# First loads on one queue in the order of use, no idle products, and means of |w| through DRAM, in an attention and gate kernel on eight cores

## The chip, the cores and the metric

The kernel runs on all eight cores of one Trainium2 chip (trn2). Each core computes 1,024 of the 8,192 output rows and needs nothing from the others. The metric is device time in microseconds of the slowest core; lower is better.

## What is computed

```python
def reference(L0_attn_x, L0_attn_Wq, L0_attn_Wk, L0_attn_Wv, L0_attn_Wo, L0_ffn_weight, L0_ffn_bias):
    # x: (1, 8192, 2048), weights (2048, 2048), all float32
    xn = _layernorm(x, axis=-1)                      # eps 1e-5, no scale, no shift
    # attention: 16 heads of 128, q, k, v = xn @ W.T
    scores = jnp.einsum('bhsd,bhtd->bhst', q, k) * SCALE
    scores = SOFTCAP * jnp.tanh(scores / SOFTCAP)    # SOFTCAP 30
    allowed = (j <= i) & (i - j < WINDOW)            # WINDOW 1024
    p = jax.nn.softmax(scores, axis=-1)
    s = (p @ v) @ Wo.T
    # gate: a product with the signs of the weight, times the row's mean of |w|
    alpha = jnp.mean(jnp.abs(w), axis=1, keepdims=True)
    bw = jnp.where(w >= 0, 1.0, -1.0) * alpha
    g = _silu(xn @ bw.T + bias)
    return x + s * g
```

## The kernel before

A core loads a slab of 2,048 rows of x (its own 1,024 and the 1,024 ahead of them, which the window reaches), 16 tiles of 128 rows (x0 to x15). Five engines run programs written out by hand, tied by semaphores; nothing reorders them.

**The start.** SP (`prog_sync`) issues the 16 loads of x (line 173, 1 MB each) into a ring of six buffers, the seventh and later ones as buffers come free; behind them stand the first quarter of the bias (line 174) and the first 512 KB of the natural weight (`nat_load`, line 179). For each tile DVE takes the statistics (lines 549 to 554), POOL forms the reciprocal root (230), minus mean times that (232) and the normalised tile in bf16 (237). PE transposes it in 16 pieces (327) into PSUM, and ACT evicts these in two halves (483) into `xn_fm`. The weights of q, k and v come in eight groups of 256 columns; POOL issues their loads (line 221), which read f32 and write bf16 (2 MB read, 1 MB written). Wv of group 0 is issued once x0 has landed, Wk behind tile 1's normalisation, Wq behind tile 7's.

**Group 0.** PE runs 20 product tiles T0 to T19 in `block0`'s order, with the transposes of tiles 2 to 15 set between them (`follow0`): transposes 0 and 1, T0 (v, needs x0, x1 and Wv), transposes 2 and 3, T1 (v, needs x3 evicted), transpose 4, T2 (k, needs Wk), transpose 5, T3, transpose 6, T4, transpose 7, T5 and so on. Ahead of it and around the first two transposes PE multiplies a cleared tile with itself, 40, 16 and 4 times (`idle_run`, line 310); nobody reads the products.

**Groups 1 to 7.** A slot is one product tile of group g and then a piece of the attention of group g-1: scores (374, 377), tanh and exp on ACT (492, 498), masks on DVE (589, 594), values (389). SP transposes the result through a DMA (194).

**The gate.** Four blocks `ob` of 512 output columns. DVE has summed |w| of the natural weight row by row over the groups (567) and the two halves are added (643). To spread 512 means over all partitions, DVE scales the identity by four columns of the sums (`diagonals`, 572), PE multiplies by a matrix of 1/2048 (449, f32) and DVE copies the result (657); this is a slot of its own ahead of each block's eight product tiles (457). A product tile goes through DVE (times alpha, 671), POOL (bias, 278), ACT (tanh, 531) and DVE (649). The last group's 18 attention pieces run in the first 18 of these 36 slots. Then 32 output tiles (470).

PE may run two product tiles ahead of the eviction (`bank_free`).

Of the kernel before, what the change touches and what calls it, by code (L numbers as in the profile page):

```python
# [7 lines left out]
F32 = mybir.dt.float32  # L8
# [22 lines left out]
    "ident_ld", "const_ld", "half_set", "idle_set", "act_set", "x_st", "x_mv", "x_rstd", "x_nmr", "xn_done", "xtr_mm", "xev",  # L31
# [1 line left out]
    "pv_mm", "rc_done", "norm_done", "o_tr", "abs_row", "abs_sum", "diag_set", "sgn_done", "bias_half", "u_done",
# [2 lines left out]
SEM_RINGS = {"x_ld": NXB, "w_ld": NW, "bias_ld": 4, "nat_ld": 1, "xr_ld": NXR, "y_st": NY}


def build_nc():
# [263 lines left out]
    def prog_tensor(e):  # L303

        idle = q_fm[0][:, 0, 0:512]
        e.wait_ge(S["idle_set"], 1)

        def idle_run(n):
            for _ in range(n):
                e.matmul(o_ps[:, 0:2].rearrange("p a b -> p (a b)"), idle[:, 0:128], idle, start=True, stop=True)  # L310
# [163 lines left out]
    def prog_scalar(e):  # L474
# [58 lines left out]
        for ob in range(4):  # L533
            for i in range(9):

                if i >= 2:
                    gate(8 * ob + i - 2)
                elif i == 0 and ob >= 1:
                    gate(8 * ob - 1)
                if 9 * ob + i < 18:  # L540
                    group(7, 9 * ob + i)
        gate(31)

    def prog_vector(e):
        e.memset(q_fm[0][:, 0, 0:512], 0.0).then_inc(S["idle_set"], 1)
# [23 lines left out]

        def diagonals(ob):  # L570
            for j in range(4):
                m = e.tensor_scalar(diag[:, j], ident[:], asum[:, 0, 4 * ob + j:4 * ob + j + 1], None, ALU.mult)
            m.then_inc(S["diag_set"], 1)
# [40 lines left out]
        for g in range(1, NG):  # L614
            p = g % 2
            for t in range(20):
# [13 lines left out]
                if g == 7 and t == 18:  # L630
                    e.wait_ge(S["abs_sum"], 1)

                    e.wait_ge(S["s_mm"], 18 * 7)
                    diagonals(0)
# [17 lines left out]
        for ob in range(4):  # L652
            T = T_ffn(ob, 0)
            e.wait_ge(S["proj_mm"], T + 1)
            if ob >= 1:
                e.wait_ge(S["ev_dve"], T - 20)
            e.tensor_copy(alpha_b[:], pr_ps[:, T % 2]).then_inc(S["ev_dve"], 1)
            if ob >= 1:
                gate(8 * ob - 1)
            attention(7, 9 * ob)  # L660
            if ob < 3:
                diagonals(ob + 1)
# [87 lines left out]
```

## Time and profile before

| | |
|---|---|
| median of 3 runs | 964.37 us (962.49 to 1105.06) |
| the profiled execution | 963.08 us, span of its slowest core (core 6) 961.5 us |
| spans of the eight cores | 959.3 to 961.5 us |
| busy, core 6 | PE 937.8, DVE 352.6, ACT 355.0, POOL 117.7 us |
| DMA | 98.75 MB, mean 103 GB/s |

The span runs from a core's first instruction to its last; 1.6 us of the execution lie outside it. All times below are us from the span's start.

### The profile page before, as it was taken

The page shows a single profiled execution, that of the slowest core. Times are in us where ns is not written, and L with a number is a line of the kernel's source. Part 1 is how long each engine was busy: PE and PEld are TensorE (multiplying, and loading weights), DVE is VectorE, ACT ScalarE, POOL GpSimd, SP SyncE. Part 2 cuts the span into 40 slices and gives each one's busy share as a digit, 9 for nine tenths or more (in the row PEclk, how much of TensorE's full clock was granted, in tenths as well). Part 3 has the DMA queues.
Part 4 walks back from the last instruction along what each step waited for, and adds up shares of the span by engine and source line. Part 5 has one row for each costly group of instructions (what it writes and reads, how often), then busy time and mean ns, then how long its engine had stood idle before and what let it go on. Part 6 is the DMA issues. An engine that isn't in the chain of part 4 may idle for free.

```text
span 961.5 us, 16307 instructions; the slowest of 8 cores (959.3 to 961.5 us)
## 1 busy us (share of the span) xinstructions
PE 937.8 (98%) x6384; PEld 577.9 (60%) x6492; DVE 352.6 (37%) x750; ACT 355.0 (37%) x374; POOL 117.7 (12%) x129
## 2 busy tenths in 40 slices
PE   7899999999999999999999999999999999999998
PEld 3566548755864785586578558656855554444443
DVE  3662023233332322333233333333335575443333
ACT  2355154534434443444444244435436651100000
POOL 4473000000000000000000000000003344420000
PEclk9799999999999999999999999999999999999999
DMA  9996084352334325143441615333042517559972
GB/s 236 301 292 131 1 153 78 59 107 50 73 72 94 73 51 121 49 73 72 94 72 34 118 49 93 72 77 68 6 83 56 94 24 163 88 96 225 226 210 77
DMA packets 40523, 98.75 MB, mean 103 GB/s; under 512 B 20224, under 2 KB 20480, under 8 KB 33280
## 3 DMA queue, kind: packets, MB, share of 16 engines
q0 software_dynamic: 5760, 41.95, 27.0%
q1 hardware_dynamic: 34112, 55.59, 21.0%
q8 instruction: 53, 0.87, 0.4%
q10 hardware_dynamic: 576, 0.17, 0.1%
q14 instruction: 22, 0.18, 0.1%
HBM read 127.05 MB, written 8.39 MB: 141 GB/s over the span
## 4 chain that ended last, share of the span: by engine, by line
PE 94%; DMA 2%; issue 1%; DVE 1%; ACT 1%; POOL 0%; SPq 0%; DVEq 0%; ACTq 0%; POOLq 0%
PE pr_ps L345 23%; PE pr_ps L335 23%; PE pr_ps L354 11%; PE pr_ps L470 11%; PE pr_ps L457 11%; PE o_ps L389 7%; PE s_ps L374 5%; DMA xbuf<-xs 2%; PE s_ps L377 1%; PE s_ps L327 1%; ACT xn_fm L483 0%; PE pr_ps L449 0%; DVE stats L549 0%; POOL xn_tm L237 0%; DVE om L685 0%
## 5 line engine op out<-in xcount | busy, mean ns | idle before, releaser
L492 ACT ACTIVATE s_ps<-s_ps 128x1024 f32<-128x1024 f32 x144 | 145.2, 1008 | 346.6 <-PE s_ps L374 193.9
L345 PE MATMUL pr_ps<-wring,xn_fm 128*128 128x256 bf16 x2048 | 238.4, 276 | 6.8 <-ACT xn_fm L483 3.6
L335 PE MATMUL pr_ps<-xn_fm,wring 128*128 128x512 bf16 x992 | 227.5, 379 | 1.7
L345 PEld LDWEIGHTS pr_ps<-wring,xn_fm 128*128 128x128 bf16 x2048 | 201.8, 99 | 39.4 <-issue 7.5
L335 PEld LDWEIGHTS pr_ps<-xn_fm,wring 128*128 128x128 bf16 x1024 | 99.2, 98 | 111.6
L498 ACT ACTIVATE ebuf<-s_ps 128x1024 bf16<-128x1024 f32 x144 | 147.5, 1025 | 21.2 <-ACT s_ps L492 0.8
L354 PE MATMUL pr_ps<-xn_fm,wring 128*128 128x512 bf16 x496 | 113.4, 379 | 0.8
L457 PE MATMUL pr_ps<-wring,xn_fm 128*128 128x512 bf16 x498 | 112.4, 379 | 0.9
L470 PE MATMUL pr_ps<-wring,o_fm 128*128 128x512 bf16 x501 | 110.1, 379 | 0.6
L621 DVE CAST k_fm<-pr_ps 128x512 bf16<-128x512 f32 x56 | 38.7, 692 | 181.3 <-PE pr_ps L335 181.3
L624 DVE CAST v_aug<-pr_ps 128x512 bf16<-128x512 f32 x56 | 38.7, 692 | 144.9 <-PE pr_ps L345 144.9
L470 PEld LDWEIGHTS pr_ps<-wring,o_fm 128*128 128x128 bf16 x512 | 50.1, 98 | 60.4
L457 PEld LDWEIGHTS pr_ps<-wring,xn_fm 128*128 128x128 bf16 x512 | 49.7, 98 | 58.1 <-issue 0.3
L354 PEld LDWEIGHTS pr_ps<-xn_fm,wring 128*128 128x128 bf16 x512 | 49.6, 98 | 57.8
L374 PE MATMUL s_ps<-q_fm,k_fm 128*128 128x512 bf16 (+3 forms) x254 | 72.9, 339 | 1.4
L389 PEld LDWEIGHTS o_ps<-v_aug,ebuf 128*128 128x128 bf16 x1152 | 67.9, 97 | 7.6 <-issue 1.4
L389 PE MATMUL o_ps<-v_aug,ebuf 128*128 128x129 bf16 x1152 | 70.6, 219 | 1.1 <-DVE ebuf L594 0.7
L549 DVE BATCH_NORM_STATS2 stats<-xbuf 128x6 f32<-128x512 f32 x64 | 39.6, 681 | 26.9 <-DMA xbuf<-xs 26.8
L685 DVE TENSOR_TENSOR om<-pr_ps,xn_fm 128x512 f32<-128x512 f32 x32 | 22.1, 692 | 60.5 <-PE pr_ps L470 60.5
L628 DVE CAST q_fm<-pr_ps 128x512 bf16<-128x512 f32 x28 | 19.4, 692 | 66.2 <-PE pr_ps L354 66.2
L278 POOL TENSOR_TENSOR ubuf<-ubuf,bias_sb 128x512 f32<-128x512 f32 x24 | 36.3, 1512 | 56.5 <-DVE ubuf L671 54.6
L671 DVE TENSOR_TENSOR ubuf<-pr_ps,alpha_b 128x512 f32<-128x512 f32 x32 | 22.1, 691 | 51.9 <-PE pr_ps L457 51.6
(48 smaller groups left out, 457.1 us busy)
## 6 DMA issues: line engine op xcount, KB each, us to landing
xbuf<-xs SPq DMA_DIRECT2D x16, 1024.0 KB, 17.2
nat<-wfr SPq DMA_DIRECT2D x32, 512.0 KB, 6.8
wring<-wv POOLq DMA_DIRECT2D x8, 1024.0 KB, 10.7
wring<-wk POOLq DMA_DIRECT2D x8, 1024.0 KB, 11.0
wring<-wq POOLq DMA_DIRECT2D x8, 1024.0 KB, 11.7
wring<-wf POOLq DMA_DIRECT2D x8, 1024.0 KB, 10.4
wring<-wo POOLq DMA_DIRECT2D x8, 1024.0 KB, 14.5
xr<-xs SPq DMA_DIRECT2D x32, 256.0 KB, 11.6
```

The lines of the kernel that those rows point to most:

```text
L335: m = e.matmul(pr_ps[:, T % 2], w[:, dk, oc * 128:oc * 128 + 128], xn_fm[:, dk, nb * 512:nb * 512 + 512], start=(dk == 0), stop=(dk == 15))
L345: m = e.matmul(pr_ps[:, T % 2, c * 256:c * 256 + 256], xn_fm[:, dk, rows:rows + 128], w[:, dk], start=(dk == 0), stop=(dk == 15))
L354: m = e.matmul(pr_ps[:, T % 2], w[:, dk, oc * 128:oc * 128 + 128], xn_fm[:, dk, 1024 + nb * 512:1024 + nb * 512 + 512], start=(dk == 0), s ...
L374: m = e.matmul(bank[:, 0:cut], k_fm[p][:, h, (kc + s) * 128:(kc + s + 1) * 128], q_fm[p][:, h, q0:q0 + cut], start=True, stop=True)
L389: m = e.matmul(o_ps[:, j, 0:129], ebuf[:, 9 * qB + slot_of(c), j * 128:j * 128 + 128], v_aug[p][:, 4 * qB + c, h, 0:129], start=(c == j), ...
L457: m = e.matmul(pr_ps[:, T % 2], xn_fm[:, dk, 1024 + tc * 128:1024 + tc * 128 + 128], w_half(w_f(ob, dk // 8))[:, dk % 8], start=(dk == 0), ...
L470: m = e.matmul(pr_ps[:, T % 2], o_fm[:, dk, tc * 128:tc * 128 + 128], w_half(w_o(ob, dk // 8))[:, dk % 8], start=(dk == 0), stop=(dk == 15))
L492: e.activation(s_ps[:, b:b + 2], s_ps[:, b:b + 2], AF.Tanh, scale=float(SCALE / CAP)).then_inc(S["tanh_done"], 1)
L498: e.activation(ebuf[:, 2 * k:2 * k + 2], s_ps[:, b:b + 2], AF.Exp, scale=float(CAP)).then_inc(S["exp_done"], 1)
L549: m = e.bn_stats(stats[:, t % 2, 6 * c:6 * c + 6], xbuf[t % NXB][:, 512 * c:512 * c + 512])
L621: m = e.tensor_copy(k_fm[p][:, oc, nb * 512:nb * 512 + 512], pr_ps[:, T % 2])
L624: m = e.tensor_copy(v_aug[p][:, 2 * j:2 * j + 2, :, 0:128], pr_ps[:, T % 2].rearrange("p (c h d) -> p c h d", c=2, h=2))
```

## The change

**The queue.** The 16 loads of x leave SP and go to POOL. It issues x0, x1, Wv, x2, x3, Wk, x4, x5 back to back before its first computation, then x(t+6) behind tile t's normalisation, and Wq behind tile 1's instead of tile 7's. SP then begins with the bias quarter and the first piece of the natural weight.

**The normalisation.** POOL's minus-mean step goes; DVE forms minus the mean, and POOL normalises in two halves, each with its own signal, so that PE may transpose the first half while the second is made.

**No products of zeros.** The 60 idle products go.

**The means.** The natural weight is read with partition p holding rows 16p to 16p+15 (a piece takes every sixteenth row). DVE scales the sums, SP stores them to DRAM (64 bytes a partition) and reads them back as four broadcasts of 512 values. Diagonals, f32 products and copies go, so the gate has 32 slots instead of 36, and the 18 attention pieces lie in 18 slots that all hold a product tile.

On POOL, at the start of the program, before (`xbuf_43` to `xbuf_48` are the six buffers of x):

```order
5 L223 MEMSET mhalf 128x1
6 L221 DMA wring<-wv 128x4096
7 L230 TENSOR_TENSOR mv<-mv,mhalf 128x1
8 L232 TENSOR_SCALAR mv<-mv 128x1
9 L237 TENSOR_SCALAR xn_tm<-xbuf_43,mv 128x2048
10 L230 TENSOR_TENSOR mv<-mv,mhalf 128x1
11 L232 TENSOR_SCALAR mv<-mv 128x1
12 L237 TENSOR_SCALAR xn_tm<-xbuf_44,mv 128x2048
13 L221 DMA wring<-wk 128x4096
```

and after:

```order
6 L235 DMA xbuf_43<-xs 128x2048
7 L235 DMA xbuf_44<-xs 128x2048
8 L230 DMA wring<-wv 128x4096
9 L235 DMA xbuf_45<-xs 128x2048
10 L235 DMA xbuf_46<-xs 128x2048
11 L230 DMA wring<-wk 128x4096
12 L235 DMA xbuf_47<-xs 128x2048
13 L235 DMA xbuf_48<-xs 128x2048
14 L248 TENSOR_TENSOR mv<-mv,mhalf 128x1 [waits half_set,x_mv]
15 L254 TENSOR_SCALAR xn_tm<-xbuf_43,mv 128x1024 [waits x_rstd]
16 L254 TENSOR_SCALAR xn_tm<-xbuf_43,mv 128x1024
17 L235 DMA xbuf_43<-xs 128x2048 [waits xn_done]
```

Eight loads now stand ahead of the first root, Wk ahead of x4, and every tile brings one more issue.

On PE, in the gate, around the second block's alpha slot, before:

```order
489 L457 MATMUL pr_ps<-wring,xn_fm 128x512 x16
490 L374 MATMUL s_ps<-q_fm,k_fm 128x512 x2
491 L449 MATMUL pr_ps<-diag,meanm 128x128 x4
492 L374 MATMUL s_ps<-q_fm,k_fm 128x128
493 L377 MATMUL s_ps<-q_fm,k_fm 128x384
494 L374 MATMUL s_ps<-q_fm,k_fm 128x256
495 L377 MATMUL s_ps<-q_fm,k_fm 128x256
496 L457 MATMUL pr_ps<-wring,xn_fm 128x512 x16
```

and after:

```order
485 L456 MATMUL pr_ps<-wring,xn_fm 128x512 x16
486 L383 MATMUL s_ps<-q_fm,k_fm 128x512 x2
487 L456 MATMUL pr_ps<-wring,xn_fm 128x512 x16
488 L383 MATMUL s_ps<-q_fm,k_fm 128x128
489 L386 MATMUL s_ps<-q_fm,k_fm 128x384
490 L383 MATMUL s_ps<-q_fm,k_fm 128x256
491 L386 MATMUL s_ps<-q_fm,k_fm 128x256
492 L456 MATMUL pr_ps<-wring,xn_fm 128x512 x16
```

The four f32 products are gone, and the scores that stood behind them stand behind a product tile.

```diff
@@ prog_sync
-        for t in range(16):
-            if t >= NXB:
-                e.wait_ge(S["xn_done"], t - NXB + 1)
-            e.dma_start(out=xbuf[t % NXB][:], in_=xs[x_row(t):x_row(t) + 128, :]).then_inc(R["x_ld"][t % NXB], 16)
         e.dma_start(out=bias0[:], in_=biasb[:, 0:512]).then_inc(R["bias_ld"][0], 16)
+        def alpha_load(ob):
+            row = means[32 * ob:32 * ob + 32].rearrange("p b -> (p b)")
+            e.dma_start(out=alpha[ob][:], in_=row.partition_broadcast(128)).then_inc(R["alpha_ld"][ob], 16)
...
-            e.dma_start(out=nat[:], in_=wfr[(k // 2) * 128:(k // 2) * 128 + 128,
-                                           (k % 2) * 1024:(k % 2) * 1024 + 1024]).then_inc(R["nat_ld"][0], 16)
+            e.dma_start(out=nat[:], in_=wfr.rearrange("(p b) d -> b p d", b=16)[
+                k // 2, :, (k % 2) * 1024:(k % 2) * 1024 + 1024]).then_inc(R["nat_ld"][0], 16)
...
+            if U == 26:
+
+                e.wait_ge(S["mean_set"], 1)
+                e.dma_start(out=means, in_=asum[:, 1]).then_inc(S["mean_st"], 16)
+                e.wait_ge(S["mean_st"], 16)
+                alpha_load(0)
             if U == 27:
 
+                for ob in range(1, 4):
+                    alpha_load(ob)
@@ prog_gpsimd
-        e.wait_ge(R["x_ld"][0], 16)
+        def x_load(t):
+            e.dma_start(out=xbuf[t % NXB][:], in_=xs[x_row(t):x_row(t) + 128, :]).then_inc(R["x_ld"][t % NXB], 16)
+
+        x_load(0)
+        x_load(1)
         load(w_v(0), wv[0])
+        x_load(2)
+        x_load(3)
+        load(w_k(0), wk[0])
+        x_load(4)
+        x_load(5)
...
-            e.tensor_scalar(mv[:, t, 4:5], mv[:, t, 0:1], mv[:, t, 3:4], -1.0, ALU.mult, ALU.mult).then_inc(
-                S["x_nmr"], 1)
-            e.wait_ge(S["x_nmr"], t + 1)
             if t >= NXT:
                 e.wait_ge(S["xtr_mm"], 2 * (t - NXT + 1))
-            e.tensor_scalar(xn_tm[:, t % NXT], xbuf[t % NXB][:], mv[:, t, 3:4], mv[:, t, 4:5],
-                            ALU.mult, ALU.add).then_inc(S["xn_done"], 1)
+            for half in range(2):
+                c = slice(1024 * half, 1024 * half + 1024)
+                e.tensor_scalar(xn_tm[:, t % NXT, c], xbuf[t % NXB][:, c], mv[:, t, 4:5], mv[:, t, 3:4],
+                                ALU.add, ALU.mult).then_inc(S["xn_done"], 1)
+            if t + NXB < 16:
+                e.wait_ge(S["xn_done"], 2 * (t + 1))
+                x_load(t + NXB)
             if t == 1:
-                load(w_k(0), wk[0])
-            if t == 7:
                 load(w_q(0), wq[0])
@@ prog_tensor
-        idle_run(40)
...
         x_transpose(0)
-        idle_run(16)
         x_transpose(1)
-        idle_run(4)
...
         for ob in range(4):
-            T = T_ffn(ob, 0)
-            bank_free(T)
-            e.wait_ge(S["diag_set"], ob + 1)
-            for j in range(4):
-                m = e.matmul(pr_ps[:, T % 2, j * 128:j * 128 + 128], meanm[:], diag[:, j], start=True, stop=True)
-            m.then_inc(S["proj_mm"], 1)
-            attention(7, 9 * ob)
             e.wait_ge(S["sgn_done"], 2 * (ob + 1))
             for tc in range(8):
-                T = T_ffn(ob, 1 + tc)
+                T = T_ffn(ob, tc)
@@ prog_vector
+            e.tensor_scalar(mv[:, t, 4:5], mv[:, t, 0:1], -1.0, None, ALU.mult)
             e.tensor_scalar(mv[:, t, 5:6], mv[:, t, 1:2], EPS, None, ALU.add).then_inc(S["x_mv"], 1)
```

## Rows read from the trace of the kernel before

**Rows 1.** The page: the chain that ended last, share of the span by engine

```profile
PE 94%; DMA 2%; issue 1%; DVE 1%; ACT 1%; POOL 0%; SPq 0%; DVEq 0%; ACTq 0%; POOLq 0%
```

**Rows 2.** Waits of PE, core 6, 0 to 100 us: total, times, longest

```profile
PE s_ps L327 <- POOL xn_tm L237: 3.9, 2, 2.9
```

**Rows 3.** Timeline, core 6: start, duration, instructions merged, idle before and its releaser

```profile
1.06 57.24 SPq L173 DMA_DIRECT2D xbuf<-xs  x16
...
7.86 2.47 DVE L549 BATCH_NORM_STATS2 stats<-xbuf 128x6 f32<-128x512 f32 x4 [6.14 <-DMA xbuf<-xs]
8.38 0.68 POOL L221 DMA_DIRECT2D wring<-wv  x1 [7.22 <-DMA xbuf<-xs]
...
23.97 5.32 PE L345 MATMUL pr_ps<-wring,xn_fm 128*128 128x256 bf16 x32 [3.20 <-DMA wring<-wv]
...
34.03 2.47 DVE L549 BATCH_NORM_STATS2 stats<-xbuf 128x6 f32<-128x512 f32 x4 [4.57 <-DMA xbuf<-xs]
...
35.84 6.53 PE L345 MATMUL pr_ps<-wring,xn_fm 128*128 128x256 bf16 x32 [1.72 <-ACT xn_fm L483]
...
43.32 3.40 PE L335 MATMUL pr_ps<-xn_fm,wring 128*128 128x512 bf16 x15
```

**Rows 4.** All cores: core 3's span and mean granted clock

```profile
core 3: 961.0 us, clock 0.997
```

**Rows 5.** Timeline, core 3, the fifth tile of x until T2

```profile
34.98 2.47 DVE L549 BATCH_NORM_STATS2 stats<-xbuf 128x6 f32<-128x512 f32 x4 [4.25 <-DMA xbuf<-xs]
...
37.11 3.65 PE L345 MATMUL pr_ps<-wring,xn_fm 128*128 128x256 bf16 x32 [1.72 <-ACT xn_fm L483]
...
42.64 1.67 PE L335 MATMUL pr_ps<-xn_fm,wring 128*128 128x512 bf16 x7
```

**Rows 6.** Busy by stretch, core 6: PE, PEld, DVE, ACT, POOL, PEclk, DMA share, GB/s

```profile
0.00:17.00 17.00, 14.06 (x63) 6.19 (x65) 6.65 (x14) 3.27 (x4) 6.00 (x12) 1.00 0.88 244
...
25.00:35.00 10.00, 6.24 (x57) 4.91 (x55) 3.86 (x8) 3.65 (x5) 2.87 (x3) 0.84 1.00 258
35.00:42.00 7.00, 6.16 (x31) 4.45 (x32) 5.91 (x13) 0.70 (x1) 3.63 (x5) 0.52 1.00 330
```

**Rows 7.** DMA issues, 118 to 150 us: KB each, us from issue to landing

```profile
wring<-wq POOLq DMA_DIRECT2D x1, 1024.0 KB, 10.4
wring<-wk POOLq DMA_DIRECT2D x1, 1024.0 KB, 17.3
wring<-wv POOLq DMA_DIRECT2D x1, 1024.0 KB, 23.4
```

**Rows 8.** Timeline, core 6, POOL in the middle of the normalisation

```profile
45.02 0.26 POOL L232 TENSOR_SCALAR mv<-mv 128x1 f32<-128x1 f32 x1 [0.18 <-POOL mv L230]
45.51 2.05 POOL L237 TENSOR_SCALAR xn_tm<-xbuf,mv 128x2048 bf16<-128x2048 f32 x1 [0.23 <-POOL mv L232]
...
48.75 2.05 POOL L237 TENSOR_SCALAR xn_tm<-xbuf,mv 128x2048 bf16<-128x2048 f32 x1 [0.23 <-POOL mv L232]
```

**Rows 9.** Timeline, core 6, PE around the third alpha slot

```profile
785.94 1.05 PE L449 MATMUL pr_ps<-diag,meanm 128*128 128x128 f32 x8
786.84 3.62 PE L457 MATMUL pr_ps<-wring,xn_fm 128*128 128x512 bf16 x15
791.18 1.01 PE L389 MATMUL o_ps<-v_aug,ebuf 128*128 128x129 bf16 x15 [0.73 <-DVE ebuf L594]
```

**Rows 10.** The natural weight: landing time, one issue, the sum that reads it

```profile
nat<-wfr SPq DMA_DIRECT2D x16, 512.0 KB, 6.4
...
149.51 0.51 SPq L179 DMA_DIRECT2D nat<-wfr  x1
...
159.87 1.22 DVE L567 TENSOR_REDUCE asum<-nat 128x1 f32<-128x1024 f32 x1
```

**Rows 11.** Timeline, core 6: SP's transposes behind group 7's last values; the first alpha products

```profile
699.55 17.98 SPq L194 DMA_TRANSPOSE o_fm<-o_nm  x2
...
714.90 1.11 PE L449 MATMUL pr_ps<-diag,meanm 128*128 128x128 f32 x8
```

More of the change, by code:

```diff
@@ L30 @@
 SEMS = (
[L31 removed]
+    "ident_ld", "const_ld", "half_set", "idle_set", "act_set", "x_st", "x_mv", "x_rstd", "xn_done", "xtr_mm", "xev",
     "ones_set", "proj_mm", "ev_act", "ev_dve", "s_mm", "tanh_done", "exp_done", "mask_done",
[L33 removed]
+    "pv_mm", "rc_done", "norm_done", "o_tr", "abs_row", "abs_sum", "mean_set", "mean_st", "sgn_done", "bias_half", "u_done",
     "th_done", "z_done", "out_done",
 )
[L36 removed]
+SEM_RINGS = {"x_ld": NXB, "w_ld": NW, "bias_ld": 4, "nat_ld": 1, "alpha_ld": 4, "xr_ld": NXR, "y_st": NY}
 def build_nc():
@@ L48, in build_nc @@
     wfr = nc.dram_tensor("wfr", [D, D], F32, kind="ExternalInput").ap()
+    means = nc.dram_tensor("means", [128, 16], F32, kind="Internal").ap()
     biasb = nc.dram_tensor("biasb", [128, D], F32, kind="ExternalInput").ap()
@@ L86, in build_nc @@
     bias_sb = nc.alloc_sbuf_tensor_at("bias_sb", [128, 3, 512], F32, offset=at(k_fm[0]))
-    diag = nc.alloc_sbuf_tensor_at("diag", [128, 4, 128], F32, offset=at(k_fm[0]) + 6144)
+    alpha_at = [at(alpha_b), at(k_fm[0]) + 6144, at(q_fm[0]), at(q_fm[0]) + 2048]
+    alpha = [nc.alloc_sbuf_tensor_at(f"alpha{i}", [128, 512], F32, offset=alpha_at[i]) for i in range(4)]
     ubuf = nc.alloc_sbuf_tensor_at("ubuf", [128, 2, 512], F32, offset=at(v_aug[0]))
@@ L112, in T_ffn @@
     def T_ffn(ob, i):
-        return 160 + 9 * ob + i
+        return 160 + 8 * ob + i
     def T_out(n):
-        return 196 + n
+        return 192 + n
     def block0(T):
@@ L276, in prog_gpsimd @@
                 n = 8 * ob + tc
-                e.wait_ge(S["ev_dve"], T_ffn(ob, 1 + tc) - 19)
+                e.wait_ge(S["ev_dve"], T_ffn(ob, tc) - 19)
                 e.tensor_tensor(ubuf[:, n % 2], ubuf[:, n % 2], bias_of(ob), ALU.add).then_inc(S["u_done"], 1)
@@ L282, in prog_gpsimd @@
                         S["bias_half"], 1)
-            e.wait_ge(S["proj_mm"], T_ffn(ob, 8) + 1)
+            e.wait_ge(S["proj_mm"], T_ffn(ob, 7) + 1)
             if ob == 0:
@@ L303, in prog_tensor @@
     def prog_tensor(e):
[L305 to L310, printed above, removed]
-        idle_run(40)
         e.wait_ge(S["ident_ld"], 16)
@@ L325, in x_transpose @@
             for half in range(2):
+                e.wait_ge(S["xn_done"], 2 * t + half + 1)
                 for dk in range(8 * half, 8 * half + 8):
@@ L459, in prog_tensor @@
                 m.then_inc(S["proj_mm"], 1)
-                attention(7, 9 * ob + 1 + tc)
+                attention(7, 8 * ob + tc)
         e.wait_ge(S["o_tr"], 16 * 32)
@@ L520, in prog_scalar @@
                     e.dma_start(out=tri[:], in_=trih).then_inc(S["const_ld"], 16)
-                    e.dma_start(out=meanm[:], in_=meanh).then_inc(S["const_ld"], 16)
                     e.dma_start(out=vcol_sb[:], in_=vcol).then_inc(S["const_ld"], 16)
@@ L533, in prog_scalar @@
         for ob in range(4):
[L534 to L541, printed above, removed]
+            for i in range(8):
+                if 8 * ob + i >= 1:
+                    gate(8 * ob + i - 1)
+                if 8 * ob + i < 18:
+                    group(7, 8 * ob + i)
         gate(31)
     def prog_vector(e):
-        e.memset(q_fm[0][:, 0, 0:512], 0.0).then_inc(S["idle_set"], 1)
+        e.memset(q_fm[0][:, 0, 0:1], 0.0).then_inc(S["idle_set"], 1)
         for t in range(16):
@@ L553, in prog_vector @@
             e.wait_ge(S["x_st"], 2 * t + 2)
+            e.tensor_scalar(mv[:, t, 4:5], mv[:, t, 0:1], -1.0, None, ALU.mult)
             e.tensor_scalar(mv[:, t, 5:6], mv[:, t, 1:2], EPS, None, ALU.add).then_inc(S["x_mv"], 1)
-        e.wait_ge(S["const_ld"], 16 * 3)
+        e.wait_ge(S["const_ld"], 16 * 2)
         for h in range(2):
             e.tensor_copy(v_aug[0][:, :, h, 128:129], vcol_sb[:])
-        e.wait_ge(S["xn_done"], 16)
+        e.wait_ge(S["xn_done"], 32)
         for h in range(2):
@@ L568, in abs_rows @@
                             apply_absolute_value=True).then_inc(S["abs_row"], 1)
[L570 to L573, printed above, removed]
         def signs(ob, half):
@@ L629, in prog_vector @@
                 m.then_inc(S["ev_dve"], 1)
[L630 to L634, printed above, removed]
                 attention(g - 1, t)
@@ L643, in prog_vector @@
                         e.tensor_tensor(asum[:, 0], asum[:, 0], asum[:, 1], ALU.add).then_inc(S["abs_sum"], 1)
+                        e.wait_ge(S["abs_sum"], 1)
+                        e.tensor_scalar(asum[:, 1], asum[:, 0], 1.0 / D, 0.0, ALU.mult, ALU.add).then_inc(
+                            S["mean_set"], 1)
                     elif t in (10, 11):
@@ L652, in prog_vector @@
         for ob in range(4):
[L653 to L662, printed above, removed]
+            e.wait_ge(R["alpha_ld"][ob], 16)
             for tc in range(8):
                 n = 8 * ob + tc
-                T = T_ffn(ob, 1 + tc)
+                T = T_ffn(ob, tc)
                 e.wait_ge(S["proj_mm"], T + 1)
-                if tc == 0:
-                    e.wait_ge(S["ev_dve"], T - 20)
                 if n >= 2:
                     e.wait_ge(S["z_done"], n - 1)
-                e.tensor_tensor(ubuf[:, n % 2], pr_ps[:, T % 2], alpha_b[:], ALU.mult).then_inc(S["ev_dve"], 1)
-                attention(7, 9 * ob + 1 + tc)
-                if tc >= 1:
+                e.tensor_tensor(ubuf[:, n % 2], pr_ps[:, T % 2], alpha[ob][:], ALU.mult).then_inc(S["ev_dve"], 1)
+                attention(7, 8 * ob + tc)
+                if n >= 1:
                     gate(n - 1)
@@ L724, in _prep_in_maps @@
     ident = np.eye(128, dtype=ml_dtypes.bfloat16)
-    meanm = np.full((128, 128), 1.0 / 2048.0, dtype=np.float32)
     in_maps = []
@@ L738, in _prep_in_maps @@
             "xs": xsc, "wq": wq_b, "wk": wk_b, "wv": wv_b, "wf": wf_b, "wo": wo_b,
-    "wfr": wfr, "biasb": biasb, "vcol": vc, "trih": tri, "identh": ident, "meanh": meanm,
+    "wfr": wfr, "biasb": biasb, "vcol": vc, "trih": tri, "identh": ident,
         })
```

4 lines of the change are left out of this document (removed).

## The prediction

> **What bounds the kernel now.** I read the chain that ended last first. PE holds 94% of it and the DMA 2% [rows 1]: nearly the whole span is PE working without a gap, so only two things count, PE's own instructions and the stretch in which PE still waits for first data. The timeline of core 6 shows that stretch. Statistics of x0 begin at 7.86, T0 starts at 23.97 after a wait for Wv, T1 at 35.84 and T2 at 43.32 [rows 3]; from T2 on PE runs from tile to tile. Its other waits up to 100 us end on the normalised tile, 3.9 us in two waits [rows 2]. The DMA engines are busy all the time from 25 to 42 us (share 1.00 twice, 258 and 330 GB/s) [rows 6], so the start is the time in which x0 to x4, Wv and Wk come in, followed by one normalisation.
>
> Which transfer ends last must be read on two cores. On core 6 T1 took 6.53 us [rows 3], at a granted clock of 0.52, which is the 1.2 GHz level [rows 6]; there PE itself was the last. On core 3 T1 took 3.65 us, PE then waited, and T2 started at 42.64, 7.66 us after the statistics of x4 began at 34.98 [rows 5]. With that chain core 6 could have had T2 at 34.03 + 7.66 = 41.7. So x4's landing is the bound that both share, and T1's clock is a second one close behind. From T2 to the end of the span core 6 needs 961.5 - 43.32 = 918.2 us, core 3 961.0 - 42.64 = 918.4 [rows 3 to 5]. I carry T2 to the end with 918.4.
>
> **The loads.** Before and after, the same seven transfers (x0 to x4, Wv, Wk) must be in before T2; the order among them changes when T0 starts, but not when the last of them lands. What changes is the head. Before, SP issues x0 at 1.06 and its statistics begin 6.8 us later [rows 3]; 1.05 MB at 244 GB/s [rows 6] are 4.3 us, so 2.5 us lie around the data. On POOL's queue a weight landed 10.4 us after its issue; two more issued about 0.6 us behind each other came at 17.3 and 23.4 us from theirs, so their landings lie 7.5 and 6.7 us apart (17.3 - 10.4 + 0.6 and 23.4 - 17.3 + 0.6), 7.0 to 7.1 in the mean; that is a weight's data, and 3.4 us lie around it [rows 7]. In the crowded start Wv took 23.97 - 8.38 = 15.6 us [rows 3], of which 7 are its own and about 3.2 those of the x packets that alternate with it; that leaves 5.4. So POOL's queue starts 0.9 (3.4 - 2.5) to 2.9 (5.4 - 2.5) us later than SP's. In this gap SP's queue moves what now stands first on it, 0.79 MB of bias and natural weight, 3.2 us at 244 GB/s; if POOL's queue starts early, these bytes share the engines with x0, and the shift tends to 3.2 all the same. On the other side, x5 no longer runs ahead of Wk's end, worth up to a microsecond or two. I take a shift of 2.0 us for x4's landing, with 0 and 3.2 as ends.
>
> The Trainium skill (DMA: Bandwidth & Descriptors, Specifications) gives a first byte after about 1 us on the gpsimd path and 0.6 us on the other. By it the shift would be 0.4 us, and the sum below 1.6 us lower; the 15.6 us of Wv speak against so small a difference.
>
> **The normalisation.** POOL's minus-mean step goes: from its start to the start of the normalisation are 45.51 - 45.02 = 0.49 us [rows 8]. DVE gains one 128x1 instruction (0.1 us in the chain) and the second half adds an issue (0.1). Net -0.3. POOL's period per tile is 48.75 - 45.51 = 3.24 us [rows 8]; less 0.5, plus an issue of 0.68 [rows 3] and 0.2 for the second half and the wait, it is about 3.6. PE takes a tile every 4.3 us (the product 3.4 [rows 3], the 16 transposes 0.9), so POOL stays hidden; without that cover it would be 0.4 us a tile. Wq now stands ahead of x8. With x4 at 36.0, x5 to x7 take 3.2 us each (330 GB/s [rows 6]), Wq 7 and x8 3.2: statistics of x8 at 55.8, its transposes possible at about 62.3. PE wants them 18.6 us behind T2, at 62.9. Hidden by about half a microsecond; if Wq or x run slower by 10%, 1 us shows.
>
> **T2 after.** Core 3: 42.64 + 2.0 - 0.3 = 44.3. Core 6, freed of its late T1: 41.7 + 1.7 = 43.4. Spans before the gate's gain: 962.7 and 961.8.
>
> **The idle products.** The 60 products lie in time in which PE waited, so taking them out saves nothing. They do feed the clock. T0 moves to about 19 to 20 us (x0, x1 and Wv are 3.3 + 3.3 + 6.6 of data behind 5 to 6 us) and will run at the lower level, hidden, since T1 waits for x3. T1 starts near 36 to 37 (x3 lands about 1 us later than before, as all of Wv and none of Wk is ahead of it) and takes 6.5 us as on core 6, until 43: still not past x4's bound. I put this at 0; the ends are 0 and, if T2 also runs at the lower level, 3.4 us (its time doubles).
>
> **The gate.** An alpha slot costs PE 786.84 - 785.94 = 0.90 us of products [rows 9]; four of them are 3.6. In the shortened slot the masks came late and PE waited 0.73 for them [rows 9]; now a product tile lies there. Together -4.3. DVE loses copies and diagonals. Where block 1's seventh tile now meets masks and a sign pass in one slot DVE has about 5.5 us of work against 3.9 on PE; two PSUM banks hide that. The means: SP's transposes of group 7 stand at 699.55, the store follows, and alpha of block 0 is wanted by the first eviction some 4 us behind 714.90 [rows 11], so 19 us cover a store, a wait and one load, and nothing else waits on SP meanwhile. Cost 0.
>
> The natural weight: issued at 149.51, read at 159.87 [rows 10], so 10.4 us against a landing of 6.4 [rows 10]: 4 us of slack, and DVE may be about 4 us late more before PE's banks are full. The Trainium skill (the same page, Latency and other measured facts) tells that copies whose rows lie 512 KiB apart run at 207 GB/s and at 4 MiB at 103; the new piece steps by 128 KiB. If halved, the 2.2 us of data become 4.3, within the slack.
>
> **The sum.** Slowest core 962.7 - 4.3 = 958.4 against 961.5, so -3.1. The profiled execution of 963.08 becomes 960.0; the 963.08 lies 1.3 below the median of the runs shown and 0.6 above the fastest, so I leave the number as it is.
>
> **The rivals.**
> (1) *The order wins at the head as well.* POOL's queue starts after its lower bound, or x5's share counts in full: T2 of the slowest core falls to about 41.7, bounded by T1. Then 41.7 + 918.4 - 4.3 = 955.8, with the 1.6 outside the span 957.4. For it: the single weight's 3.4 us. Against: Wv's 15.6.
> (2) *Slower: the clock.* Without the idle products PE comes to T1 cold, stands still for x4 and meets T2 and T3 at the lower level: T1 shows what that does, 6.53 against 3.65 [rows 3, 5]. Each such tile costs 3.4, two cost 6.8: 960.0 + 6.8 = 966.8. It decides from the first such tile on, since its 3.4 are more than the gain of 3.1. Against it: the granted level rose within T1's 6.5 us on core 6, and on core 3 a pause of some microseconds ahead of T2 cost nothing.
> (3) *A feed breaks.* POOL cannot hold eight loads in its queue and blocks ahead of the first root, or the strided natural weight at several times its 6.4 us stops DVE 32 times: 1 us beyond the banks each is 32 us, 990 us.
> (4) *The change does not do what it says:* SP's 0.79 MB and POOL's queue interleave, so that x0 is not first. It is the shift's upper end, 961.2, and lies within the forecast.
>
> **How the numbers follow.** Forecast (960.0, with 4 in it) 0.55; rival 1 0.25; rival 2 0.17; rival 3 0.03. Adding to 960.0 the shift's ends (-2.0, +1.2), 1 for x8 and 3.4 for one cold tile, and less for rival 1, the range is 956 to 967. Two per cent are 19 us, about what a measurement can tell from no change; no saving of that size is in sight (0.01), a loss only by rival 3 (0.03), so 0.96 for within 2%.
>
> **What would show it.** After: T0 near 19 to 20; statistics of x4 on all cores near 35 to 37.5, later than the 34 of before; T1 at about 6.5 us; T2 near 43.5 to 44.5; T2 to the end near 914.1; no wait of PE in the gate; no wait of DVE for the natural weight. It is wrong if x4's statistics begin before 34 (rival 1), if products after T1 last 0.43 us each (rival 2), or if T2-to-end is not shorter by 4 to 5.

## The result and the profile after

| | before | after |
|---|---|---|
| median | 964.1 us (8 runs) | 960.67 us (8 runs) |
| ratio to before, 95% interval | | 0.9972 [0.9962, 0.9982] |
| profiled: span of the slowest core | 961.5 | 959.1 |

The change saves 0.28%, clear of noise and far below 2%. The forecast was 960.0. Some executions of every kernel, two of the eight before, run several per cent longer because the cores of one die show a lower granted clock; the ratios and the mean spans below leave these out.

The waits of PE, core 6 after, from 0 to 100 us and then from 100 to 960 us (us in total, times, longest):

```profile
PE s_ps L336 <- POOL xn_tm L254: 23.6, 7, 17.8
PE pr_ps L354 <- ACT xn_fm L482: 4.4, 3, 1.9
...
PE pr_ps L456 <- DVE wring L571: 0.5, 1, 0.5
```

The wait for Wv ahead of T0 is gone; PE now waits for normalised tiles, 17.8 us of it before its first instruction. The timeline of core 6 after, whose rows answer to [rows 3]:

```profile
12.42 2.47 DVE L545 BATCH_NORM_STATS2 stats<-xbuf 128x6 f32<-128x512 f32 x4 [11.22 <-DMA xbuf<-xs]
...
25.55 5.35 PE L354 MATMUL pr_ps<-wring,xn_fm 128*128 128x256 bf16 x32 [1.25 <-ACT xn_fm L482]
...
37.40 2.47 DVE L545 BATCH_NORM_STATS2 stats<-xbuf 128x6 f32<-128x512 f32 x4 [5.71 <-DMA xbuf<-xs]
...
38.18 5.84 PE L354 MATMUL pr_ps<-wring,xn_fm 128*128 128x256 bf16 x32 [1.25 <-ACT xn_fm L482]
...
44.97 3.40 PE L344 MATMUL pr_ps<-xn_fm,wring 128*128 128x512 bf16 x15
```

x0's statistics begin 4.6 us later than before, x4's 3.4 us, T2 starts 1.65 us later. From T2 to the end core 6 takes 959.1 - 44.97 = 914.1 us instead of 918.2. On this core the start loses and the gate gains; of the 1.65 us before T2 the experiments below say how much is more than the spread of single executions.

POOL on core 3 after, beside [rows 8]:

```profile
48.57 0.58 POOL L235 DMA_DIRECT2D xbuf<-xs  x1 [0.56 <-POOL xn_tm L254]
49.18 0.57 POOL L248 TENSOR_TENSOR mv<-mv,mhalf 128x1 f32<-128x1 f32 x1
49.99 2.37 POOL L254 TENSOR_SCALAR xn_tm<-xbuf,mv 128x1024 bf16<-128x1024 f32 x2 [0.24 <-POOL mv L248]
52.91 0.58 POOL L235 DMA_DIRECT2D xbuf<-xs  x1 [0.56 <-POOL xn_tm L254]
```

Its period is 52.91 - 48.57 = 4.34 us: two halves 2.37, then 0.56 in which it waits for its own result before it may reuse the buffer, 0.58 for the issue, 0.57 for the root and 0.24 in which it waits for the root. PE takes a tile every 4.35.

The one new wait in the gate, core 6 after, in order of time (all eight cores have it, 0.5 us each):

```profile
812.30 0.69 DVE L650 TENSOR_TENSOR ubuf<-pr_ps,alpha 128x512 f32<-128x512 f32 x1 [2.16 <-PE pr_ps L456]
812.90 0.68 DVE L639 SCALAR_TENSOR_TENSOR xn_fm<-tbuf,ubuf 128x512 bf16<-128x512 f32 x1
...
813.50 2.29 DVE L571 TENSOR_SCALAR wring<-wring 128x4096 bf16<-128x4096 bf16 x1
...
816.05 2.32 PE L456 MATMUL pr_ps<-wring,xn_fm 128*128 128x512 bf16 x10 [0.47 <-DVE wring L571]
```

DVE's sign pass for the last block begins behind the seventh tile's eviction and ends at 815.79; the block's first product needs it and starts at 816.05, with only the eighth tile in between. Before, the alpha slot lay between as well. The DMA issues of after (KB each, median us to landing):

```profile
nat<-wfr SPq DMA_DIRECT2D x32, 512.0 KB, 4.8
xbuf<-xs POOLq DMA_DIRECT2D x16, 1024.0 KB, 19.5
```

### The profile page after: what moved, and what is told of

Read it like the earlier page. It is cut to its first block, busy times and chain, and to the rows that moved or that the text cites. A ratio compares the mean times of both kernels' runs of the same rounds, so it can differ in the third digit from the quotient of the medians.

```text
span 959.1 us, 16109 instructions; the slowest of 8 cores (957.1 to 959.1 us)
## 1 busy us (share of the span) xinstructions
PE 920.3 (96%) x6294; PEld 568.7 (59%) x6400; DVE 345.1 (36%) x747; ACT 354.9 (37%) x374; POOL 127.5 (13%) x145
## 4 chain that ended last, share of the span: by engine, by line
PE 94%; DMA 2%; issue 1%; POOL 1%; DVE 1%; ACT 0%; DVEq 0%; POOLq 0%; ACTq 0%
PE pr_ps L354 23%; PE pr_ps L344 23%; PE pr_ps L469 11%; PE pr_ps L363 11%; PE pr_ps L456 11%; PE o_ps L398 7%; PE s_ps L383 5%; DMA xbuf<-xs 2%; PE s_ps L336 1%; PE s_ps L386 1%; POOL xn_tm L254 0%; DVE stats L545 0%; ACT xn_fm L482 0%; DVE wring L571 0%; POOL xbuf L235 0%
## 5 line engine op out<-in xcount | busy, mean ns | idle before, releaser
L354 PEld LDWEIGHTS pr_ps<-wring,xn_fm 128*128 128x128 bf16 x2048 | 201.3, 99 | 36.7 <-issue 5.0
L497 ACT ACTIVATE ebuf<-s_ps 128x1024 bf16<-128x1024 f32 x144 | 147.3, 1023 | 21.5 <-ACT s_ps L491 1.3
L650 DVE TENSOR_TENSOR ubuf<-pr_ps,alpha 128x512 f32<-128x512 f32 x32 | 22.1, 692 | 59.0 <-PE pr_ps L456 58.9
## 6 DMA issues: line engine op xcount, KB each, us to landing
wring<-wv POOLq DMA_DIRECT2D x8, 1024.0 KB, 10.3
```

Source lines behind the costliest of these rows:

```text
L354: m = e.matmul(pr_ps[:, T % 2, c * 256:c * 256 + 256], xn_fm[:, dk, rows:rows + 128], w[:, dk], start=(dk == 0), stop=(dk == 15))
L497: e.activation(ebuf[:, 2 * k:2 * k + 2], s_ps[:, b:b + 2], AF.Exp, scale=float(CAP)).then_inc(S["exp_done"], 1)
```

## The experiments

Every time is compared through its ratio to the kernel before on the same chip, as the experiments ran on several chips. Means over the eight cores of each profiled execution, us from the span's start (start of the statistics of x0, x1 and x4; start of T0; duration of T1; start of T2; span minus T2), worked out from the timelines:

| kernel | x0 | x1 | x4 | T0 | T1 lasts | T2 | T2 to end | time | ratio |
|---|---|---|---|---|---|---|---|---|---|
| before | 8.5 | 11.7 | 34.1 | 25.0 | 5.1 | 42.0 | 918.5 | 964.1 | 1 |
| after | 11.6 | 14.8 | 36.5 | 24.7 | 5.9 | 43.8 | 914.2 | 960.67 | 0.9972 |
| e1 gate only | 8.2 | 11.8 | 35.1 | 25.9 | 4.9 | 43.0 | 914.3 | 960.13 | 0.9955 |
| e2 start only | 11.6 | 14.7 | 36.3 | 24.7 | 5.8 | 43.6 | 918.6 | 964.62 | 0.9999 |
| e3 idle back | 11.8 | 15.0 | 37.5 | 27.1 | 5.5 | 44.6 | 914.2 | 961.42 | 0.9969 |
| e4 held | 8.9 | 12.3 | 35.5 | 22.0 | 5.7 | 42.8 | 914.7 | 959.96 | 0.9949 |
| e5 x0, x1 on SP | 8.2 | 18.0 | 34.4 | 26.9 | 5.1 | 43.0 | 914.5 | 960.43 | 0.9960 |
| e6 e5 + idle | 8.5 | 18.1 | 34.7 | 26.9 | 4.1 | 41.8 | 914.7 | 959.30 | 0.9951 |
| e7 one piece | 11.7 | 15.0 | 36.7 | 25.2 | 5.4 | 44.0 | 914.3 | 960.93 | 0.9968 |
| e8 rows as before | 11.3 | 14.4 | 35.7 | 24.4 | 5.5 | 43.0 | 914.8 | 960.37 (1 run) | |
| e9 e4, Wq late | 8.7 | 12.2 | 34.9 | 21.8 | 5.8 | 42.2 | 914.7 | 959.56 | 0.9954 |
| e10 e9, x0 on SP | 8.4 | 11.8 | 34.5 | 21.5 | 5.7 | 41.8 | 915.1 | 959.14 | 0.9950 |
| e11 e10 + idle | 8.6 | 12.0 | 34.7 | 22.5 | 5.4 | 41.9 | 915.1 | 959.18 | 0.9950 |
| e12 e10, x6 on from SP | 8.5 | 11.9 | 35.9 | 20.8 | 5.8 | 43.1 | 918.1 | 963.97 | 0.9996 |

The 95% intervals reach 0.001 to 0.0019 to each side. Two executions with the same start differ by 0.8 us in mean T2 (after, e8) and by 1.0 (before, e1), so a difference of T2 below 1 us between two single profiles says little. T2 to the end holds the store of the last tile, which ends from 3.5 to 4.5 us behind the start of DVE's last instruction. Counted only from T2 to that instruction the means are 914.75 before and 914.8 in e2; 910.6 in after, e1, e3, e5, e7 and e8; 910.8 in e4, 910.9 in e6, 911.0 in e9, 911.3 in e10 and e11, and 914.1 in e12.

Every execution also has the spans of its eight cores, and their mean is a finer measure of the whole than one profile. Against before on the same chip it moved by -3.9 us in e1, +0.85 in e2, -2.5 in e3, -4.1 in e4, -3.7 in e5, -4.4 in e6, -2.6 in e7, -4.05 in e9, -4.2 in e10, -4.25 in e11 and -0.3 in e12; from one execution of a kernel to another it varies by 0.05 to 0.4 us (standard deviation). For the changed kernel itself the spans of before on its chip are known from one execution only.

**e1, e2: the two parts alone.** e1 is the changed kernel with the start of before: SP's loads as below, POOL's program, the idle products and the normalisation as they were.

```diff
+        for t in range(16):
+            if t >= NXB:
+                e.wait_ge(S["xn_done"], t - NXB + 1)
+            e.dma_start(out=xbuf[t % NXB][:], in_=xs[x_row(t):x_row(t) + 128, :]).then_inc(R["x_ld"][t % NXB], 16)
...
-        x_load(0)
-        x_load(1)
```

> Only the gate's part of the change (means through DRAM, 32 slots), the start as in the kernel before (loads of x on SP, Wv behind x0, idle products, one-piece normalisation). Theory: the changed kernel's -3.4 us is -4.3 from the gate and about +1 from the start; then T2 stays at 41 to 43.5 us, T2 to the end is 914.2, the slowest span 957.2 and the ratio to before about 0.9955, which is faster than the changed kernel by about 1 us. Rival: the start gains something too and the gate less; then this kernel is slower than the changed one (961 to 962 us).

e2 is the reverse, the changed start with the old gate.

> Only the start's part of the change (all first loads on POOL's queue, halves, no idle products), the gate as before. Theory: statistics of x4 at 35.3 to 37.4 us and T2 at 43 to 45 as in the changed kernel, T2 to the end 918.4, slowest span 963.3, ratio to before 1.001 to 1.002. Rival (the start gains): ratio below 0.999.

The gate alone came out by the theory, at 0.9955 [0.9942, 0.9968]. The start alone is at 0.9999 [0.999, 1.0009], between the theory's 1.001 to 1.002 and the rival's less than 0.999, so its ratio bears out neither. T2 to the end is 914.3 and 918.6. In the time of the slowest core the start as a whole has no effect that the runs can tell from none, and T2 alone (43.6 and 43.8 with it, 42.0 and 43.0 without) is within the spread of the profiles. The mean span is not: 961.4 us before (16 executions) against 962.2 in e2 (10 executions, same chip). So the changed start costs the mean core 0.85 us; the slowest core is only 0.1 longer (962.94 against 962.85 in the mean), as the cores of e2 end closer together. The gate alone takes 3.9 us off the mean core.

**e3: the clock.** `idle_run` of 40, 16 and 4 put back into the changed kernel.

> The changed kernel with the 60 idle products put back. Theory (x4's landing is the bound on most cores, the low clock level in T0 and T1 is hidden): T1 falls below 6 us on some cores, T2 moves by 0 to -1 us on the cores where T1's end stood last (cores 0 and 6), the time changes by 0 to -1 us. Rival (the clock costs the start): T2 falls by 2 us or more on all cores and the time by 2 us or more.

Core 3 of e3:

```profile
27.30 3.65 PE L363 MATMUL pr_ps<-wring,xn_fm 128*128 128x256 bf16 x32 [0.85 <-ACT xn_fm L493]
...
37.82 6.24 PE L363 MATMUL pr_ps<-wring,xn_fm 128*128 128x256 bf16 x32 [1.25 <-ACT xn_fm L493]
```

T0 runs at the higher level on all cores (3.65) but later, as it stands behind the products; T1 comes after a pause and is slow all the same. T2 did not come earlier. That it came 0.8 later goes with x4 landing 0.9 later in this execution, which the idle products do not explain. The rival falls: the ratio is 0.9969 against 0.9972.

**e4: the bytes ahead of x0.**

```diff
+        e.wait_ge(S["xn_done"], 28)
         e.dma_start(out=bias0[:], in_=biasb[:, 0:512]).then_inc(R["bias_ld"][0], 16)
```

> The changed kernel with SP's bias quarter and first piece of the natural weight held back until x is nearly all normalised. Theory of the bytes ahead: those 0.79 MB are 3.2 us of data in front of x0, so statistics of x0 move from 11-12 to about 8.5-9.5 and of x4 by -2 to -3, T2 by up to -2 until T1 bounds it, time -1.5 to -2.5 us. Theory of the late queue: POOL's queue delivers its first data late by itself, statistics of x0 and x4 move by less than 1 us, and the time by less than 1 us.

x0's statistics move from 11.6 to 8.9, as the theory of the bytes ahead says. In this one profile x4's move by 1.0 and T2 by 1.0, half of what it says; the mean span, 1.6 us below e3 on the same chip, and the ratio (0.9949 against 0.9972, intervals that overlap) agree with its 1.5 to 2.5 us. So POOL's queue is hardly late by itself; most of x0's delay comes with the 0.79 MB beside it. Core 6 of e4:

```profile
1.60 1.23 POOL L236 DMA_DIRECT2D xbuf<-xs  x2 [0.44 <-issue]
...
9.43 2.47 DVE L546 BATCH_NORM_STATS2 stats<-xbuf 128x6 f32<-128x512 f32 x4 [8.22 <-DMA xbuf<-xs]
```

POOL issues x0 at 1.60, where SP issued it at 1.06 [rows 3]. From issue to statistics are 8.9 - 1.6 = 7.3 us in the mean of e4's cores, and 8.5 - 1.06 = 7.4 before. On one core PE now waited for x8 and T2 to the end rose, core 3 to 915.96:

```profile
61.82 0.61 PE L337 MATMUL s_ps<-ident,xn_tm 128*128 128x128 bf16 x8 [0.52 <-POOL xn_tm L255]
62.99 0.61 PE L337 MATMUL s_ps<-ident,xn_tm 128*128 128x128 bf16 x8 [0.57 <-POOL xn_tm L255]
```

These are x8's transposes; Wq stands ahead of it in the queue. On the other cores the small rise of T2 to the end is that of the last store.

**e5, e6: x0 and x1 on SP.** With e4's edit, SP issues the two and POOL no longer does:

```diff
+        for t in range(2):
+            e.dma_start(out=xbuf[t][:], in_=xs[x_row(t):x_row(t) + 128, :]).then_inc(R["x0_ld"][t], 16)
...
-        x_load(0)
-        x_load(1)
```

> As e4 (bias and natural weight held back), and x0 and x1 on SP's queue again, issued first; all else in the order of use on POOL's queue, whose head is then Wv. Theory of the late queue: SP's queue fills the time before POOL's delivers, so x0's statistics begin near 8, x4's near 33 to 34 (34 before), T2 near 41 to 42 on all cores (43 to 45 in the changed kernel), time -2 to -3 us against the changed kernel, about 958. Rival (the order or the bytes ahead decide, not the queue's head): no change against e4.

> As e5, with the idle products back. With x4 landing early T1 becomes the bound, so the clock counts now. Theory: T1 takes 3.65 to 6 us instead of 5.3 to 6.5, T2 earlier by 0 to 1.5 us than in e5 where T1 stood last, time 0 to -1 us. Rival (the clock is hidden still): same T2 as e5.

x4 came earlier (34.4) but x1 much later. Core 3 of e5:

```profile
1.06 0.89 SPq L172 DMA_DIRECT2D xbuf<-xs  x2
...
1.59 0.69 POOL L233 DMA_DIRECT2D wring<-wv  x1 [0.43 <-issue]
...
8.61 2.47 DVE L549 BATCH_NORM_STATS2 stats<-xbuf 128x6 f32<-128x512 f32 x4 [7.42 <-DMA xbuf<-xs]
...
18.88 2.47 DVE L549 BATCH_NORM_STATS2 stats<-xbuf 128x6 f32<-128x512 f32 x4 [7.09 <-DMA xbuf<-xs]
...
27.70 5.99 PE L355 MATMUL pr_ps<-wring,xn_fm 128*128 128x256 bf16 x32 [1.25 <-ACT xn_fm L483]
...
38.17 5.32 PE L355 MATMUL pr_ps<-wring,xn_fm 128*128 128x256 bf16 x32 [2.70 <-ACT xn_fm L483]
```

Wv was issued on the other queue just behind x1, and x1's statistics began 10.3 us behind x0's (9.8 in the mean). In e10, where x1 stands ahead of Wv on POOL's queue, it is 3.5: the two orders show what sharing the DMA engines costs x1. T0 became late, T1 the last to end, and T2 gained 0.8 us against the changed kernel instead of the 2 of the theory, which so missed; the time was 960.43 where about 958 was expected. Here the clock counts: with the idle products back (e6) T1 lasts 4.1 us in the mean instead of 5.1, T2 comes at 41.8, 1.2 earlier, and the mean span falls by 0.7.

**e7: one piece.** Normalisation of 2,048 columns in one instruction.

> The changed kernel with the normalisation in one piece. Theory: POOL's step takes 2.05 instead of 2.37 us but PE's transposes begin only at its end; from x4's statistics to T2 7.2 to 7.7 us instead of 7.1, so T2 later by 0.1 to 0.6 and the time same within 0.6 us. Rival (the halves matter for the pace of POOL): POOL's period falls from 4.3 to 4.0 us and the time falls.

On core 3 x4's statistics began at 37.89 and T2 at 45.09, 7.20 us; after with halves 7.1, before 7.66. So most of the gain comes without the halves, which add 0.1. POOL's period fell to 4.0, with no effect on the time.

**e8: rows of the natural weight as before.**

> The changed kernel with the natural weight read in 128 adjacent rows a piece, as before, instead of every sixteenth row; the stored means then belong to other columns, nothing else differs. Theory (the step of 128 KiB between rows costs nothing): median from issue to landing 4.8 us in both. Rival: contiguous rows land in 4 us or less; or the 6.8 us of before return, which would make the stepped rows the faster form.

```profile
nat<-wfr SPq DMA_DIRECT2D x32, 512.0 KB, 6.5
```

This kernel's gate multiplies by the means of other rows, so it serves for the landing time alone. The median is 6.5 us with adjacent rows against 4.8 with every sixteenth, on the slowest core of each. The median varies from core to core: over all cores of all runs it is 3.9 to 7.3 us with every sixteenth row (88 cores, middle 4.7) and 4.9 to 7.3 with adjacent rows (24 cores of before, e2 and e8, middle 6.55). So the stepped form is not slower here, and mostly faster, as the second rival says; that the rows' distance is the cause, and not what else was on the DMA engines, is not shown.

**e9 to e11: Wq later, x0 alone on SP.** e9 is e4 with `load(w_q(0), wq[0])` at `t == 5` instead of 1; e10 adds x0 on SP (x1 stays on POOL); e11 adds the idle products.

> e4 with Wq issued behind tile 5's normalisation instead of tile 1's, so that x8 to x11 stand ahead of it. Theory (in e4 x8 lands too late for an earlier T2, and PE waits for its normalisation between T5 and T7): statistics of x8 move from about 55.5 to 48 to 50, T2 to the end comes back from 914.2 to 916.0 to 914.1 to 914.3 on all cores, T2 as in e4 (42 to 43.5), time -0.5 to -1 us against e4. Rival (T2 to the end varies for another cause): no change of it.

> As e9, and x0 alone on SP's queue, x1 first on POOL's. Theory: in e5 x1 on SP shared packets with Wv on POOL and landed at 18; with one transfer only on SP x0 lands near 7.5 to 8.5 before POOL's queue delivers, x1 near 11 to 12, T0 at 21 to 22.5, statistics of x4 at 32.5 to 34, T2 at 40.5 to 42, time 957 to 958.5. Rival (POOL's queue starts late whatever stands on SP, and the seven transfers take the same engine time): x4 no earlier than 35.

> As e10 with the idle products back. Theory: where T1's end stands last the higher clock level in T1 gives up to 1 us, as from e5 to e6; the time is 0 to 1 us below e10. Rival (as from the changed kernel to e3): no gain, as x4 stands last.

x8 moved to 46.4 to 49.1 us, but T2 to the end stayed at 914.7 in e9 and rose to 915.1 in e10, where 914.1 to 914.3 had been expected. The rows of core 0 of e10 show the price, first POOL, then PE:

```profile
45.50 0.58 POOL L237 DMA_DIRECT2D xbuf<-xs  x1 [0.89 <-POOL xn_tm L255]
46.08 0.55 POOL L232 DMA_DIRECT2D wring<-wq  x1
46.62 0.59 POOL L249 TENSOR_TENSOR mv<-mv,mhalf 128x1 f32<-128x1 f32 x1
47.45 2.37 POOL L255 TENSOR_SCALAR xn_tm<-xbuf,mv 128x1024 bf16<-128x1024 f32 x2 [0.24 <-POOL mv L249]
```

```profile
48.79 0.61 PE L337 MATMUL s_ps<-ident,xn_tm 128*128 128x128 bf16 x8
49.97 0.61 PE L337 MATMUL s_ps<-ident,xn_tm 128*128 128x128 bf16 x8 [0.57 <-POOL xn_tm L255]
```

POOL's 4.34 us leave no room for Wq's issue, and tile 6 comes late. T2 fell by 2.0 against the changed kernel, and 0.7 to 0.9 of it was given back (911.3 against 910.6 to DVE's last instruction, 915.1 against 914.2 to the end). e10's time, expected at 957 to 958.5, was 959.14. It is at 0.9950 [0.9936, 0.9964] of before, some 2 us under the changed kernel's 0.9972; the two intervals just touch, and e10 can't be told apart by interval from e1, e4, e5, e6 and e9. With the idle products (e11) nothing changes, since x4 stands last.

**e12: the later loads of x back on SP.**

> As e10 (x0 on SP, bias and natural weight held, Wq behind tile 5's normalisation), and x6 to x15 back on SP, each issued once tile t-4 is normalised. Theory: in e9 and e10 POOL's period of 4.3 us a tile (0.58 of an issue and 0.56 of waiting for its own result in it), with Wq's issue of 0.55 on top, made PE wait 0.9 us ahead of T4, which is why T2 to the end rose to 915.1; without the x issues POOL's period is about 3.3 us, T2 to the end returns to 914.1 to 914.3 on all cores, T2 stays at 40.7 to 42.6, and the time falls by 0.7 to 1 us against e10's 959.1, to about 958.3. Rival (x on SP beside Wq on POOL, or x6 beside x4 and x5, slows what is wanted first): x4 or x8 later, T2 to the end above 915, no gain.

The theory fell, the rival came true and stronger. Core 0:

```profile
28.05 25.82 SPq L174 DMA_DIRECT2D xbuf<-xs  x5
...
35.63 2.47 DVE L548 BATCH_NORM_STATS2 stats<-xbuf 128x6 f32<-128x512 f32 x4 [7.33 <-DMA xbuf<-xs]
43.28 2.47 DVE L548 BATCH_NORM_STATS2 stats<-xbuf 128x6 f32<-128x512 f32 x4 [4.49 <-DMA xbuf<-xs]
...
48.71 0.61 PE L336 MATMUL s_ps<-ident,xn_tm 128*128 128x128 bf16 x8 [2.41 <-POOL xn_tm L257]
...
50.33 5.30 PE L344 MATMUL pr_ps<-xn_fm,wring 128*128 128x512 bf16 x16
```

x6 on SP's queue, issued at 28, ran beside x4 and x5 of POOL's; x5 came 7.7 us behind x4 instead of 3.5. PE waited 2.4 us ahead of T3, and T3, behind a pause, took 5.3 us instead of 3.6, at a granted clock of 0.68 from 50.3 to 55.6, so part of it ran at the lower level. That is the effect of rival 2 of the prediction, but on few cores: T2 took 4.6 to 4.7 us on cores 4 and 7, T3 5.3 on core 0, and all else 3.6, though every core waited ahead of T3. Core 1 lost 3.6 us at T3 by the wait alone, at the full level (T2 at 42.68, T3 at 50.62 instead of 47.03). So most of the loss is the late tiles. POOL's pace, freed, never got to show.

## Why the prediction was right, and where its steps were not

- **The sum.** 960.0 forecast, 960.67 measured; -3.1 against a measured -2.7 (0.9972 of 964.1). The mechanism is a gate that gains and a start that loses part of it. e1 shows the gain in time and in spans, e2 the loss in the mean span (0.85 us) but not in the time of the slowest core. The sum took core 3 as the slowest: its T2 was forecast at 44.3 and came at 44.29. Core 6 was forecast at 43.4, came at 44.97 and became the slowest, as its x4 came 3.4 us later than before, not 2.0, and its T1 ended last.
- **The gate.** -4.3 was forecast; T2 to the end fell from 918.5 to 914.2, so -4.25. Inside it a step missed: I let the two PSUM banks hide DVE's full slot and wrote that PE would not wait in the gate. PE waited 0.5 us, not for a bank but for the sign pass of the last block, which the alpha slot had covered. Without that wait the gate would have saved 4.7, 0.4 more than the 3.6 and 0.73 of the forecast; where the 0.4 lie is not shown.
- **x4's landing.** A shift of 2.0 was forecast within 0 to 3.2; it was 2.4 in the mean (36.5 against 34.1), of which up to 1 us can be the spread of single executions (e1, with the start of before, has 35.1). The step that failed is POOL's queue starting 0.9 to 2.9 us later: with the bytes held back x0 came 0.4 later (e4), and these are the later issue. The bytes alone, which the prediction had as its other way to the upper end, moved x0 by 2.7 us and x4 by 1.0. That the shift's size came out near although POOL's queue is not late is luck. That one transfer on SP (e9 to e10, 34.9 to 34.5) recovers 0.4 more is within the spread.
- **T0.** Forecast near 19 to 20, measured 24.0 to 25.6. The step that failed took T0 to be bound by Wv. x0's statistics at 11.6 and POOL's 4.3 us between two tiles made x1's eviction the last. It cost nothing that shows, since T1 waits for x3's eviction anyway.
- **The normalisation.** Forecast -0.3, measured -0.6 on most cores (7.66 to 7.08). POOL's period was forecast at 3.6 and is 4.34: the 0.56 us in which POOL waits for its own result before it reissues a buffer, and the 0.3 that two halves take more than one piece, were counted as 0.2. The cover held by 0.01 us; e9 and e10 show what happens without it.
- **x8.** "Hidden by about half a microsecond" held in the changed kernel (no core waits for x8), and one core of e4 shows the wait once T2 is earlier.
- **The clock.** T1 lasted 5.2 to 6.5 us. The prediction put its cost at 0 ("still not past x4's bound"); on five cores that held, but on three T1 ended last. Core 0:

```profile
35.32 2.47 DVE L545 BATCH_NORM_STATS2 stats<-xbuf 128x6 f32<-128x512 f32 x4 [5.87 <-DMA xbuf<-xs]
...
35.90 6.51 PE L354 MATMUL pr_ps<-wring,xn_fm 128*128 128x256 bf16 x32 [1.25 <-ACT xn_fm L482]
...
43.36 3.40 PE L344 MATMUL pr_ps<-xn_fm,wring 128*128 128x512 bf16 x15
```

The trace lacks T2's first product here and on core 6 (15 instead of 16), so T2 really starts 0.22 us earlier on both. From x4's statistics to T2 are then 7.8 us here, 7.35 on core 6, the slowest, and 7.3 on core 7, against 7.08 where x4 stands last: 0.7, 0.3 and 0.3 us that T1 cost. That is 0.2 in the mean of the cores, too little for e3 to show. T2's level stayed high. Once T1 ends last on all but one core (e5), 1.2 us hang on it.
- **The rivals.** Rival 1 falls: x4's statistics began at 35.3 at the earliest, none before 34. Rival 2 falls for the changed kernel, as T2 and T3 took 3.4 to 3.6 us. Rival 3 falls: POOL issued its eight loads from 1.6 to 6.0 without a stop, and PE never waited for the sums of the natural weight. Rival 4, that SP's bytes mix with x0, came true (e4), within the forecast as it says. The prediction also has PE running from tile to tile from T2 on; PE waits 1.9 us for an eviction ahead of T5, before and after alike, so nothing in the sum hangs on it.
- **The natural weight.** The slack was not needed. Rows 128 KiB apart landed in a median 4.8 us, adjacent ones in 6.5 (e8). The Trainium skill (DMA: Bandwidth & Descriptors, Latency and other measured facts) has slower copies for rows 512 KiB and more apart; no run here has rows so far apart, and at 128 KiB none shows a loss.
- **The queue's head.** With the bytes ahead held back, x0 on POOL's queue began 0.4 us behind that of before (8.9 against 8.5, e4), and it was issued 0.54 later (1.60 against 1.06). My 0.9 to 2.9 from rows of a loaded queue were too much. The Trainium skill (DMA: Bandwidth & Descriptors, Specifications) puts 0.4 us between the two first bytes; the trace does not show it, as from issue to statistics are 7.3 us on POOL's queue and 7.4 on SP's.

## What to carry to other kernels

When loads move to another queue, look at what is left at the head of the old one: here 0.79 MB nobody needed for 100 us ran beside the first tile and cost 2.7 us of its landing. Holding them back (e4) brought the mean span to 4.1 us below before, as far as the gate alone (3.9). One queue in the order of use protects that order, and a second one can break it (x1 in e5 and x5 in e12 came late when something ran beside them), but every issue then costs the engine that owns the queue, with the wait for its own result in front: work out that engine's period per tile against the consumer's before and after. And try the parts one by one: the gate's part, which takes 4.2 us off PE, is at 0.9955 by itself, the whole change at 0.9972.

## What the runs showed of the hardware

Rows of 4 KB read 128 KiB apart landed in a median 4.8 us (512 KB, core 6 after), adjacent rows in 6.5 (e8) and 6.8 (core 6 before); the medians of the cores overlap. The second 1 MB load of x, sharing the DMA engines with a weight load of another queue (e5), let its tile's statistics begin 9.8 us behind the first tile's, where it is 3.1 to 3.6 in the other kernels' means. From issue to statistics the first load took 7.3 us on POOL's queue (e4) and 7.4 on SP's (before). Two normalisations of 1,024 columns took POOL 2.37 us, one of 2,048 columns 2.04.
